# The first group norm folded into the conv's weights and a constant

## The edit

The strips stay raw. The conv's weights are multiplied by the group's reciprocal deviation (`conv_ws`; centre row on DVE, side rows on ScalarE), and what the mean contributes is taken off as one constant for each output channel, made by a product of the summed weights with the mean. Where the conv pads with zeros, the raw strips have to hold the mean: GpSimd adds it to the outer columns, and DVE makes one row of 64 columns for each chunk and half, which is either the strip's row or the mean. The identity is made by GpSimd instead of being loaded; the load of the placed weights is split, with the conv's ahead of the strips; the numbers of warm products change; `w_sq` is made behind the pads.

```diff
 NORM_PACK = 4
 LAST_ROW = (HTILES // NORM_PACK - 1) * HALVES
-CONST_WIDTHS = (128, HC, 128, LAST_ROW + 32, SEAMS)
-
-START_WARM = 23
-STRIPS_SHARED = 2
-PLACED_WIDTHS = (3 * C, LAYERS * HC, 1)
-WARM_PRODUCTS = ((0, 14), (10, 8), (6, 8), (10, 11))
+CONST_WIDTHS = (HC, 128, LAST_ROW + 32, SEAMS, SEAMS, 2)
+
+START_WARM, PIECE_WARM = 20, {2: 4, 3: 5}
+PLACED_WIDTHS = (3 * C, 1, LAYERS * HC)
+WARM_PRODUCTS = ((0, 8), (10, 8), (6, 8), (10, 11))
 OWN = 4
 PIECE = QT // OWN
...
-STRIP_INNER = slice(1, IMG - 1)
-STRIP_EDGES = (
-    (slice(TAP_ROWS[0], TAP_ROWS[0] + CTX), slice(IMG - 1, IMG)),
-    (slice(TAP_ROWS[2], TAP_ROWS[2] + CTX), slice(0, 1)),
-    (slice(TAP_ROWS[1], CENTRE_ROW + CTX), slice(0, IMG, IMG - 1)),
-)
+PAD_ROWS, PAD_COLS = slice(0, 2 * CTX), slice(0, IMG, IMG - 1)
+CONV_ORDER = {True: (1, 2, 0), False: (1, 0, 2)}
+
+
+def seam_row(n):
+
+    return n * ROWS if n % 2 == 0 else (n + 1) * ROWS + 1
 class Chain:
...
             for n in range(CHUNKS):
                 sp.dma_start(X[:, chunk(n)], x[n]).then_inc(x_loaded[n], 16)
             sp.dma_start(consts[:], constants).then_inc(consts_loaded, 16)
+            sp.dma_start(placed[:, 0:conv_width], placed_weights[:, 0:conv_width]).then_inc(placed_loaded, 16)
             for n in range(CHUNKS):
                 first, end = strip_part(n)
                 sp.dma_start(strips[:, :, first:end, :], x_strips[:, :, first:end, :]).then_inc(strip_loaded[n], 16)
-                if n == 0:
-                    sp.dma_start(placed[:], placed_weights).then_inc(placed_loaded, 16)
+                if n == 1:
+                    sp.dma_start(placed[:, conv_width:], placed_weights[:, conv_width:]).then_inc(diag_loaded, 16)
...
         @block.gpsimd
         def _(pool):
             nc.gpsimd.memset(ones[:], 1.0).then_inc(ones_ready, 1)
+            nc.gpsimd.memset(ident, 0.0).then_inc(ident_zeroed, 1)
+            pool.wait_ge(ident_zeroed, 1)
+            nc.gpsimd.affine_select(out=ident, in_=ident, compare_op=ALU.not_equal, fill=1.0, base=0,
+                                    pattern=[[-1, 128]], channel_multiplier=1).then_inc(ident_ready, 1)
             nc.gpsimd.memset(row_of[:], 0.0).then_inc(row_of_zeroed, 1)
             pool.wait_ge(row_of_zeroed, 1)
             for a in range(HTILES // NORM_PACK):
...
                                         channel_multiplier=1).then_inc(rows_of_ready, 1)
+            pool.wait_ge(rows_of_ready, HTILES // NORM_PACK)
             pool.wait_ge(consts_loaded, 16)
-            pool.wait_ge(placed_loaded, 16)
-            for side, ky in enumerate((0, 2)):
-                for k in range(SEAMS):
-                    nc.gpsimd.tensor_tensor(conv_seam[:, side, k, :], conv_w[:, ky, :],
-                                            mask[:, k:k + 1].to_broadcast([128, C]), ALU.mult).then_inc(seam_w_ready, 1)
-
-
+            pool.wait_ge(means_ready, 1)
+            nc.gpsimd.tensor_tensor(pad_fill[:], pad_sides, gmean[:].to_broadcast([128, 2]), ALU.mult).then_inc(
+                fills_ready, 1)
+            nc.gpsimd.tensor_tensor(seam_fill[:], unmasked, gmean[:].to_broadcast([128, SEAMS]), ALU.mult).then_inc(
+                fills_ready, 1)
+            pool.wait_ge(fills_ready, 2)
+            for n in range(CHUNKS):
+                first, end = strip_part(n)
+                pool.wait_ge(strip_loaded[n], 16)
+                for h in range(HALVES):
+                    pads = strips[PAD_ROWS, h, first:end, PAD_COLS]
+                    fill = pad_fill[PAD_ROWS, :].rearrange("p (r c) -> p r c", r=1).to_broadcast([2 * CTX, end - first, 2])
+                    nc.gpsimd.tensor_tensor(pads, pads, fill, ALU.add).then_inc(pads_filled, 1)
+
+
+            pool.wait_ge(pads_filled, CHUNKS * HALVES)
+            pool.wait_ge(diag_loaded, 16)
             nc.gpsimd.tensor_tensor(w_sq[:], w_diag, w_diag, ALU.mult).then_inc(wsq_ready, 1)
...
             group_std(1)
+            act.wait_ge(placed_loaded, 16)
             act.wait_ge(norm_ready, 1)
-            for n in range(CHUNKS):
-                act.wait_ge(strip_loaded[n], 16)
-                first, end = strip_part(n)
-                for h in range(1 if n < STRIPS_SHARED else 0, HALVES):
-                    part = strip[h][:, first:end, STRIP_INNER]
-                    ins = nc.scalar.activation(part, part, ACT.Identity, bias=nshift[:], scale=rstd[:])
-                ins.then_inc(strip_act_ready, 1)
+            nc.scalar.activation(conv_ws[:, 0:3:2, :], conv_w[:, 0:3:2, :], ACT.Identity, scale=rstd[:]).then_inc(
+                side_w_ready, 1)
             act.wait_ge(wstd_in, 1)
             nc.scalar.activation(w_pow[:], w_pow[:], ACT.Abs_reciprocal_sqrt).then_inc(wstd_ready, 1)
...
-                nc.vector.tensor_copy(gmean[:], PS[:, 6, mean_column:mean_column + 1])
+                ins = nc.vector.tensor_copy(gmean[:], PS[:, 6, mean_column:mean_column + 1])
+                if done == 1:
+                    ins.then_inc(means_ready, 1)
...
                 return nc.vector.tensor_scalar(out_, in_, gmean[rows, 0:1], rstd[rows, 0:1], ALU.subtract, ALU.mult)
-            def normalise_strips(n):
-                dve.wait_ge(strip_loaded[n], 16)
-                first, end = strip_part(n)
-                if n < STRIPS_SHARED:
-                    part = strip[0][:, first:end, STRIP_INNER]
-                    normalised(part, part, slice(0, HC))
-                for rows, edge in STRIP_EDGES:
-                    part = strips[rows, :, first:end, edge]
-                    ins = normalised(part, part, rows)
-                ins.then_inc(strip_dve_ready, 1)
+            def make_seam_row(n):
+
+                dve.wait_ge(pads_filled, HALVES * (n + 1))
+                for h in range(HALVES):
+                    seam = (h * CHUNKS + n + 1) // 2 % SEAMS
+                    nc.vector.tensor_scalar(seam_rows[:, h, n, :], strips[:, h, seam_row(n), :], mask[:, seam:seam + 1],
+                                            seam_fill[:, seam:seam + 1], ALU.mult, ALU.add).then_inc(seam_rows_ready, 1)
             def add_conv(n, cols):
                 within = slice(cols.start - n * BANK, cols.stop - n * BANK)
                 nc.vector.scalar_tensor_tensor(out=X[:, cols], in0=PS[:, conv_bank(n, within), within],
-                                               scalar=conv_bias, in1=X[:, cols], op0=ALU.add,
+                                               scalar=conv_const[:], in1=X[:, cols], op0=ALU.add,
                                                op1=ALU.add).then_inc(x_updated, 1)
...
             group_norm(1, mean_column=1, entries=CHUNKS)
             dve.wait_ge(norm_ready, 1)
-            for n in range(CHUNKS):
-                normalise_strips(n)
             dve.wait_ge(placed_loaded, 16)
+            nc.vector.tensor_scalar(conv_ws[:, 1, :], conv_w[:, 1, :], rstd[:, 0:1], None, ALU.mult).then_inc(
+                centre_w_ready, 1)
+            dve.wait_ge(fills_ready, 2)
+            make_seam_row(0)
+            dve.wait_ge(centre_w_ready, 1)
+            dve.wait_ge(side_w_ready, 1)
+            nc.vector.tensor_reduce(out=conv_total[:], in_=conv_ws[:].rearrange("p k f -> p f k"),
+                                    axis=mybir.AxisListType.X, op=ALU.add).then_inc(total_w_ready, 1)
+            make_seam_row(1)
+            dve.wait_ge(const_summed, 1)
+            nc.vector.scalar_tensor_tensor(out=conv_const[:], in0=PS[:, 6, 8:9], scalar=-1.0, in1=conv_bias,
+                                           op0=ALU.mult, op1=ALU.add).then_inc(const_ready, 1)
+            dve.wait_ge(const_ready, 1)
             for n, cols in enumerate(SHARED_COLS):
                 dve.wait_ge(conv_ready, n + 1)
                 add_conv(min(n, CHUNKS - 1), cols)
...
                 ins = nc.vector.bn_stats(bn[:, n, :], X[:, cols])
                 if n == 0:
                     scale_value_weights()
+                if n + 2 < CHUNKS:
+                    make_seam_row(n + 2)
             link(ins)
             added = 0
...
             pe.wait_ge(ones_ready, 1)
             keep_warm(START_WARM)
+            for n, products in PIECE_WARM.items():
+                pe.wait_ge(x_loaded[n], 16)
+                keep_warm(products)
             pe.wait_ge(consts_loaded, 16)
             group_means(1, strip_mean)
-            pe.wait_ge(placed_loaded, 16)
             for n in range(CHUNKS):
-                pe.wait_ge(strip_dve_ready, n + 1)
-                pe.wait_ge(strip_act_ready, n + 1)
+                pe.wait_ge(strip_loaded[n], 16)
+                pe.wait_ge(pads_filled, HALVES * (n + 1))
                 seam_above = n % 2 == 0
-                seam_ky, full_ky = (0, 2) if seam_above else (2, 0)
+                seam_ky = 0 if seam_above else 2
                 beside = slice(0, IMG) if seam_above else slice(BANK - IMG, BANK)
                 rest = slice(IMG, BANK) if seam_above else slice(0, BANK - IMG)
-                def operand(h, ky, cols):
```

(74 more changed lines are left out.)

## The computation

```python
def _gn(v, G=32, eps=1e-05):
    # mean and variance of each image's groups of 2 channels over all pixels
    return ((v - m) / sqrt(s + eps))

def _L0_conv_ref(x, kernel, bias):
    context, center = split(x, 2, axis=-1)        # 32 and 32 channels
    out = conv3x3(pad(context), ctx_k)            # centre tap masked, zero padding
    return out + einsum('bhwc,cf->bhwf', center, cen_k) + bias

x = x + _L0_conv_ref(_gn(x), L0_conv_kernel, L0_conv_bias)
x = x + _L1_conv_ref(_gn(x), L1_conv_W)           # squared cosine similarities of all pixels
x = x + _L2_conv_ref(_gn(x), L2_conv_W)
x = x + _L3_conv_ref(_gn(x), ...)                 # gated sequence layer
```

## The kernel as it stood

| | |
|---|---|
| median of 3 runs | 414.87 us (414.85 to 416.71) |
| the profiled execution's own time | 414.78 us |
| its span, slowest core (core 3) | 412.9 us |
| spans of the 8 cores | 411.1 to 412.9 us |
| TensorE busy | 403.0 us (98%) |
| DVE busy | 358.3 us (87%) |
| ScalarE busy | 293.4 us (71%) |
| GpSimd busy | 25.2 us (6%) |
| mean granted clock, cores 0, 4, 6 | 0.999, 1.000, 1.000 |
| mean granted clock, the other five | 0.996 |

### One profiled run, no edit

One profiled execution on the slowest core, in us unless ns is written; L12 is line 12 of the kernel. 1 busy time (PEld: TensorE's weight loads), 2 busy tenths in 40 slices (PEclk: granted clock), 3 DMA queues, 4 the chain that ended last, 5 costly groups with the idle time before them and its releaser, 6 DMA issues.

```text
span 412.9 us, 6871 instructions; the slowest of 8 cores (411.1 to 412.9 us)
## 1 busy us (share of the span) xinstructions
PE 403.0 (98%) x2752; PEld 203.8 (49%) x2752; DVE 358.3 (87%) x298; ACT 293.4 (71%) x274; POOL 25.2 (6%) x35
## 2 busy tenths in 40 slices
PE   7999999999999999999999999999999999999996
PEld 7666444344445545455476444333434434344374
DVE  3767999599999999999867999799989989999566
ACT  1407999777768977689327999777768877689324
POOL 4200350000000000000000340000000000000000
PEclk9899999999999999999999999999999999999999
DMA  8500277887873788758700278898875887668401
GB/s 205 167 1 2 52 187 199 213 253 186 217 215 71 198 245 244 212 115 219 226 0 2 52 200 199 222 251 212 223 187 129 224 252 205 166 143 250 136 0 28
DMA packets 42048, 67.20 MB, mean 163 GB/s; under 512 B 5344, under 2 KB 11808, under 8 KB 42016
## 3 DMA queue, kind: packets, MB, share of 16 engines
q1 hardware_dynamic: 42016, 66.76, 61.3%
HBM read 3.83 MB, written 0.26 MB: 10 GB/s over the span
## 4 chain that ended last, share of the span: by engine, by line
PE 77%; DVE 8%; ACT 5%; issue 4%; DMA 3%; SPq 2%; ACTq 0%; DVEq 0%
PE PS L1118 22%; PE PS L1138 21%; PE PS L1076 21%; DVE Pq L775 4%; PE PS L920 4%; ACT R L569 3%; PE PS L956 3%; PE PS L997 1%; DMA X<-in_x_dram 1%; SPq L445 1%; DMA turned_P<-Pq 1%; DVE P L788 1%; ACT P L579 1%; ACT XS L557 1%; PE PS L1202 1%
## 5 line engine op out<-in xcount | busy, mean ns | idle before, releaser
L775 DVE STREAM_TRANSPOSE Pq<-P 128x2048 f32<-128x2048 f32 (+1 forms) x64 | 234.6, 3714 | 17.0 <-DMA turned_P<-Pq 10.3
L569 ACT ACTIVATE R<-PS 128x1024 f32<-128x1024 f32 (+1 forms) x144 | 137.0, 996 | 56.2 <-PE PS L1076 56.2
L1118 PE MATMUL PS<-P,TW 128*64 128x512 f32 (+1 forms) x560 | 129.5, 580 | 0.0
L579 ACT ACTIVATE P<-R 128x2048 f32<-128x2048 f32 (+1 forms) x68 | 126.6, 1862 | 2.2
L1076 PE MATMUL PS<-XS 128*64 128x512 f16 (+1 forms) x576 | 111.5, 374 | 3.6 <-ACT R L569 3.1
L1076 PE MATMUL PS<-XR,XS 128*64 128x512 f16 (+1 forms) x576 | 111.9, 373 | 0.0
L1138 PE MATMUL PS<-turned_P,TW 128*64 128x512 f32 (+1 forms) x464 | 107.4, 578 | 0.2 <-DVEq L803 0.2
L1118 PEld LDWEIGHTS PS<-P,TW 128*64 128x64 f32 x560 | 43.8, 137 | 69.0 <-issue 66.1
L796 DVE SCALAR_TENSOR_TENSOR X<-PS,y_unscale,X 64x512 f32<-64x512 f32 x76 | 57.0, 749 | 9.4 <-PE PS L1138 5.1
L1076 PEld LDWEIGHTS PS<-XS 128*64 128x64 f16 x576 | 36.6, 110 | 44.0 <-issue 17.2
L1138 PEld LDWEIGHTS PS<-turned_P,TW 128*64 128x64 f32 x464 | 35.8, 137 | 41.1 <-issue 32.5
(11 more groups left out here) (109 smaller groups left out, 151.3 us busy)
## 6 DMA issues: line engine op xcount, KB each, us to landing
turned_P<-Pq SPq DMA_DIRECT2D x224, 256.0 KB, 4.3
turned_P<-Pq SPq DMA_DIRECT2D x32, 64.0 KB, 2.3
turned_P<-in_strips_dram SPq DMA_DIRECT2D x3, 512.0 KB, 11.3
XR<-XS SPq DMA_DIRECT2D x20, 64.0 KB, 2.0
X<-in_x_dram SPq DMA_DIRECT2D x4, 256.0 KB, 4.4
turned_P<-in_strips_dram SPq DMA_DIRECT2D x1, 640.0 KB, 8.3
XS<-XR SPq DMA_DIRECT2D x8, 64.0 KB, 3.8
out_dram<-X SPq DMA_DIRECT2D x4, 64.0 KB, 2.0
```

The costliest lines, as they stand in the source:

```text
L569: nc.scalar.activation(tiles_of(Rr[at % R_SLOTS], step, e), PS[:, bank:bank + 2, 0:cols].rearrange("p z (c n) -> p z c n", n=HALF_BANK), A ...
L579: nc.scalar.activation(Pp[at % P_SLOTS][:, cols], Rr[at % R_SLOTS][:, cols], ACT.Square).then_inc(sq_done, 1)
L775: nc.vector.transpose(Pq[n % Q_SLOTS][:, 0:squares].rearrange("p (b j k r) -> p k j b r", b=QUADS, j=tiles, k=tiles), Pp[at % P_SLOTS][:, ...
L1118: ins = mm(sums.rearrange("p (c n) -> p c n", n=HALF_BANK), TW[:, half, tile, :], tiles_of(Pp[at % P_SLOTS], step, jj // HALF_TILES)[:, jj ...
```

## On the chip

The edit cost 1.0% of the run time.

The kernel after takes 418.85 us (median of 6 runs, 418.13 to 422.04), the kernel before 414.86 us (median of 6). The ratio is 1.0105, with a 95% interval of 1.0085 to 1.0125: slower by about 1%.

The account below looks back on a forecast made before the run. The prediction took TensorE, issuing in order, to set the end of the stretch up to the first conv; 414.9 + 1.0 for the later conv end + 1.5 for the clock dip gave about 417.4 us, range 415.5 to 419.2.

Parts of the forecast that it names:

- The freed time in front of the conv does not reach the end: Before the first conv: its first chunk could start some 2 us earlier, near 13.1, but the product behind waits for `wsq_ready`.
- The product starts about 1.0 us later, at 18.8: On TensorE behind the first chunk: last strip 17.7, pads 0.5, `w_sq` 0.6 give 18.8 against 17.82; conv ends 1.0 us later.
- 415.8 us in all for that case: After the stall: the granted clock stays whole and only the wait remains; called the strongest way to end not slower.
- The idle time brings a fall of the clock worth 1.5 us: TensorE idle 2.5 to 3.7 us before the product; a clock dip partly in chunks 1 and 2 costs 1.5 us.
- Sum: Whole kernel: 414.9 + 1.0 + 1.5, about 417.4 us; chance of slower by over 0.5% 0.62.
- The old dip: Before the conv: granted clock of 0.65 over 4.9 us cost 1.7 us before; it stops costing, swallowed by the stall.

## Review

### Why the kernel became slower, and what the prediction had right and wrong

The cause is where the squares of the similarity weights (`w_sq`) are made. In the changed kernel GpSimd makes them behind all pad additions, so behind the landing of the last strip part; the product on them is second in TensorE's order, right behind the first of four conv chunks, and nothing behind it can go ahead. With the squares made behind the pads of part 1 instead, and all else of the change kept, the kernel took 413.88 us, against 418.85 for the change and 414.86 for the kernel before. The place alone is worth 5.0 us (6.0 by the two ratios to the kernel before, 1.0105 and 0.9961, since the two were not timed side by side). The other way round, the kernel before with nothing but the squares held until the last strip part took 418.28 us, slower than before by 0.8%.

- *The freed time in front of the conv does not reach the end.* Right. The conv started at 13.08 us on the slowest core after, 15.08 on the slowest before, and TensorE then stood for 4.17 us. With the squares early, the conv ended at 23.75 to 24.87 us on the eight cores, where it had been 24.79 to 26.66 before: that is the gain that the late squares hid. Not all of it comes from the fold: the three cores of before whose clock stayed whole ended the conv at 24.79 to 25.66 us, the five with a low clock in the warm products at 26.14 to 26.66.
- *The product starts about 1.0 us later, at 18.8, since the last strip part lands at about 17.7.* Right for half of the cores (four of the eight began it between 18.27 and 18.63, three between 19.09 and 19.21), too small for the one that counts. This is the step that failed, in size: 1.0 us was added for the wait, and 2.3 us came, since one core's landing was taken for all. GpSimd began on the last pads between 17.13 and 18.98 us on the eight cores of one execution, and the slowest core's product started at 20.12, so 2.3 us later than the 17.82 of before. The landings are as far apart without the change: with the kernel before and nothing but the squares held, GpSimd could begin on them between 16.98 and 18.86 us. Before, this spread cost nothing, since no work of TensorE waited for the last part until it was due; behind the change, every late landing is a late end. The kernel with warm products in the gap, where the clock stayed whole and the wait alone remained, was slower than the kernel before by 0.44%, so 1.8 us, where the prediction had 415.8 us in all for that case.
- *The idle time brings a fall of the clock worth 1.5 us.* The mechanism was right: with 12 warm products in the gap no core's mean clock was under 0.998, and the kernel took 417.21 us instead of 418.85. The size was the lower of two: the low stretch cost core 6 1.47 us (10.02 for what took 8.55) and core 7 3.03 us (11.58), where the clock stayed at half for 6.9 us instead of 3.4. Six cores of eight had a lower mean clock (0.996 or less) in the profiled execution, four to seven in the others; before it was none to five, in the profiled execution five by a fall in the warm products ahead of the conv.
- *Sum.* 2.5 us were forecast; the medians differ by 4.0 us and the ratio gives 4.4, of which by the ratios 1.8 are the wait (forecast 1.0) and 2.5 the clock (forecast 1.5). On the slowest core the two terms are 2.3 + 1.5 = 3.8 us at the conv's end, and its span is 3.4 us above that of the slowest core before. The profiled execution (418.13 us) is the fastest of the six; what made the others longer, up to 422.04, has no trace.
- *The old dip, the low clock of the kernel before in its warm products (0.65 from 10.3 to 15.2 us on core 3), stops costing because the stall swallows it.* Not so: there was none to swallow. All cores after had a clock of 1.00 from 10.3 to 17 us. Before, TensorE had been busy for only 2.02 of the 3.30 us from 7 to 10.3 on core 3; after it is 3.17 to 3.30 on all cores. The new numbers of warm products, of which some wait for pieces of the image, fill that time. This is likely a part of what the kernel with early squares gains (no core's mean clock under 0.998 in the runs compared); it was not tried by itself, so that it is the cause is not shown.

How the loss splits: keeping the clock whole is worth 418.85 - 417.21 = 1.6 us (2.5 by the ratios 1.0105 and 1.0044), and the wait that is left 417.21 - 413.88 = 3.3 us, two kernels that were timed side by side (against the kernel before, which had the low clock in its warm products, that wait is the 1.8 us above). In their traces the latest product of the eight cores starts 18.83 - 16.32 = 2.5 us apart, and the two traced executions are 416.23 - 413.88 = 2.35 us apart: the first is the fastest of its ten, and the other 1.0 us between the medians has no trace.

Two statements of the Trainium skill's page "TensorE: Matmul & The Clock Gate" bear on this. Its section "Step-by-step: what each phase is for" says that weight loads may be pulled ahead but matmuls stay in program order; by that, chunk 1 can't pass the waiting product, and the trace agrees: its pads were ready at 15.4 us and its seam rows at 16.0, and its first matmul ran at 21.27. Its section "HAM oscillation — how this bites in real kernels" tells of waits for transfers between groups of matmuls after which the array runs at half speed; the trace agrees, with the same product at 0.70 us at 2.4 GHz and 1.22 us at 1.2 GHz.

### What to carry to other kernels

Before an operation is moved on a side engine, find who waits for it and what stands behind that waiter in its own order; here a 0.6 us operation off the critical path held up 8 us of conv. What waits for a transfer inherits the spread of its landing over the cores, and the slowest core sets the time: price it with the latest landing of all cores. Idle time of TensorE can cost twice, once by itself and once by the clock behind it, and where the wait can't go, warm products win back the second part.

### What the runs showed of the hardware

- The fall of the clock came in two sizes for much the same gap. In one execution of the kernel after, waits of 2.42 and 3.02 us at the product were followed by half speed for 3.4 us (core 3) and 6.9 us (core 7), and waits of 2.14 and 2.84 us (cores 0 and 2) by none. A single core's trace does not tell what the next execution will do.
- The landing of one 512 KB strip part, behind the same 3.1 MB of transfers on every core, spread by 1.9 us over the eight cores (17.13 to 18.98 us, by when GpSimd could begin on it). The time that the load ahead of the last two parts took to issue does not explain it: 1.60 us on the core with the latest landing and 0.66 on the one with the earliest, but 1.78 on a core where GpSimd could begin at 17.49. What makes the spread stays open.
